# A language-model block on one core: more products on constants early on, and the first input projection re-ordered

## The diff under test

It does three things. TensorE's products on the constant tile become ten at the start, and five more stand between the spreading of the first two blocks' indices and the first look-up. The low part of the first turned block is made in two steps, the first of which waits only for the first of ScalarE's two copies, and both steps now stand before VectorE's subtractions for the last 64 rows of the projection weights (`winr[.., 3, ..]`). TensorE's first two projection outputs are computed with their fifth product put behind the other four of both outputs.

```diff
--- before.py
+++ after.py
@@ -283,7 +283,7 @@
             ld_e2_odd ld_b2 e2_hi e2_split h1b_ready count_made count_copied consts pool_seq dve_seq
             tab_zero win_hi win_zero win_split folded_out m1_zero m1_hi m1_split e1_split e1_last_hi
             e1_last_split b1_hi b1_lo b1_split ddiag_ready dummy_ready tokpos_ready tabs_ready idx_bc_ready bcb_ready
-            onehot_ready h0_ready h0_copied var_ready rstd_half rstd_ready nmr_ready first_u_ready u_ready uT_psum
+            onehot_ready h0_ready h0_copied var_ready rstd_half rstd_ready first_copied win_first nmr_ready first_u_ready u_ready uT_psum
             uT_copied uT_split xbc_psum tap_ready conv_done silu_done z_psum z_copied xtok_psum xtok_copied
             dt_abs dt_exp dt_ready av_ready seg_psum g_psum e_ready wb_ready lm_ready ce_ready mt_ready bw_ready
             y_psum st_psum st_done gated ssq_done ssqe_ready rr_ready gT_psum gT_copied out_psum x1_ready res_ready
@@ -809,7 +809,9 @@
                 if b >= 2:
                     act.wait_ge(s["z_psum"], (b - 1) * TB)
                     act.wait_ge(s["xbc_psum"], (b - 1) * NCT)
-                A.copy(uT[:, b % 2, 0, :], ps[:, 6, :])
+                hi = A.copy(uT[:, b % 2, 0, :], ps[:, 6, :])
+                if b == 0:
+                    hi.then_inc(s["first_copied"], 1)
                 A.copy(uT[0:KB, b % 2, 2, :], ps[0:KB, 7, :]).then_inc(s["uT_copied"], 1)
 
             act.wait_ge(s["consts"], 1)
@@ -1192,8 +1194,13 @@
 
             def u_lo(b):
                 q = b % 2
-                dve.wait_ge(s["uT_copied"], b + 1)
+                if b:
+                    dve.wait_ge(s["uT_copied"], b + 1)
+                else:
+                    dve.wait_ge(s["first_copied"], 1)
                 V.tensor_tensor(uT[:, q, 1, :], ps[:, 6, :], uT[:, q, 0, :].bitcast(F32), ALU.subtract)
+                if b == 0:
+                    dve.wait_ge(s["uT_copied"], 1)
                 V.tensor_tensor(uT[KB:P, q, 2, :], ps[0:KB, 7, :], uT[0:KB, q, 2, :].bitcast(F32), ALU.subtract
                                 ).then_inc(s["uT_split"], 1)
 
@@ -1273,12 +1280,12 @@
             dve.wait_ge(s["win_hi"], 2)
             V.tensor_tensor(winr[:, 1, 0:NE], rawA[:, 0:NE], winr[:, 0, 0:NE].bitcast(F32), ALU.subtract)
             V.scalar_tensor_tensor(winr[:, 1, NE:NW], rawA[:, NE:NW], n1A[:, 0:1], winr[:, 0, NE:NW].bitcast(F32),
-                                   ALU.mult, ALU.subtract)
+                                   ALU.mult, ALU.subtract).then_inc(s["win_first"], 1)
+            u_lo(0)
             V.tensor_tensor(winr[0:KB, 3, 0:NE], rawB[0:KB, 0:NE], winr[0:KB, 2, 0:NE].bitcast(F32), ALU.subtract)
             V.scalar_tensor_tensor(winr[0:KB, 3, NE:NW], rawB[0:KB, NE:NW], n1B[0:KB, 0:1],
                                    winr[0:KB, 2, NE:NW].bitcast(F32), ALU.mult, ALU.subtract
                                    ).then_inc(s["win_split"], 1)
-            u_lo(0)
             first_stats(1)
             one_hot(3)
             first_stats(2)
@@ -1616,8 +1623,11 @@
                 return last
 
             pe.wait_ge(s["consts"], 1)
-            for _ in range(8):
-                mm(ps[:, 7, :], pick[:, 0, :], pick[:].rearrange("p b t -> p (b t)"))
+            def warm(n):
+                for _ in range(n):
+                    mm(ps[:, 7, :], pick[:, 0, :], pick[:].rearrange("p b t -> p (b t)"))
+
+            warm(10)
             pe.wait_ge(s["tokpos_ready"], 1)
 
             def bc_index(b):
@@ -1646,6 +1656,7 @@
 
             bc_index(0)
             bc_index(1)
+            warm(5)
             pe.wait_ge(s["tabs_ready"], 1)
             look_up(0)
             bc_index(2)
@@ -1707,8 +1718,21 @@
             pe.wait_ge(s["consts"], 2)
             turn_u(0)
             look_up(2)
-            pe.wait_ge(s["win_split"], 1)
+            pe.wait_ge(s["win_first"], 1)
             pe.wait_ge(s["win_zero"], 1)
+
+            def first_xbc():
+
+                pe.wait_ge(s["uT_split"], 1)
+                for n in range(2):
+                    w = slice(XBC0 + n * P, XBC0 + (n + 1) * P)
+                    for i, (x, y) in enumerate(((0, 0), (0, 1), (1, 0), (2, 2))):
+                        mm(ps[:, n, :], winr[:, x, w], uT[:, 0, y, :], start=(i == 0), stop=False)
+                pe.wait_ge(s["win_split"], 1)
+                for n in range(2):
+                    w = slice(XBC0 + n * P, XBC0 + (n + 1) * P)
+                    mm(ps[:, n, :], winr[:, 3, w], uT[:, 0, 2, :], start=False).then_inc(s["xbc_psum"], 1)
+
             def seg(b):
 
                 pe.wait_ge(s["av_ready"], b + 1)
@@ -1779,8 +1803,7 @@
                 mm(ps[:, 3, 0:NE], ones[0:KB, :], rawB[0:KB, 0:NE], start=False).then_inc(s["wg_psum"], 1)
 
             sum_gate()
-            project_xbc(0)
-            project_xbc(1)
+            first_xbc()
             look_up(NB - 1)
             pe.wait_ge(s["h0_copied"], 2 * NB)
             project_z(0)
```

## The computation

```python
def _rmsnorm(x, w):
    return x * jax.lax.rsqrt(jnp.mean(x * x, -1, keepdims=True) + EPS) * w
...
def _mamba2(u, in_proj_W, conv_w, conv_b, dt_bias, A_log, D, ssm_norm_w, out_proj_W):
    zxbcdt = u @ in_proj_W
    z = zxbcdt[..., :D_INNER]
    xBC = zxbcdt[..., D_INNER:D_INNER + CONV_DIM]
    dt = jax.nn.softplus(zxbcdt[..., -NHEADS:] + dt_bias)
    xBC = jax.nn.silu(_causal_dwconv(xBC, conv_w, conv_b))
...
    y = _ssd_scan(xh, dt, A, Bm, Cm) + xh * D[None, None, :, None]
    y = y.reshape(y.shape[0], y.shape[1], D_INNER)
    y = _rmsnorm(y * jax.nn.silu(z), ssm_norm_w)
    return y @ out_proj_W
...
h = _L0_tok_ref(x, L0_tok_row_emb_W, L0_tok_col_emb_W)
h = h + _L0_attn_ref(_layernorm(h, axis=-1), L0_attn_norm1_w, L0_attn_in_proj_W, ...)
h = h + _L0_ffn_ref(_layernorm(h, axis=-1), L0_ffn_Wg, L0_ffn_bg, L0_ffn_W1, ...)
```

## The kernel as it stood

| | us |
|---|---|
| median of 3 runs | 303.59 |
| lowest, highest | 303.35, 304.06 |
| profiled execution, its own time | 303.57 |
| profiled execution, span | 301.8 |
| PE busy | 273.9 (91%) |
| DVE busy | 212.1 (70%) |
| ACT busy | 169.4 (56%) |
| POOL busy | 160.4 (53%) |

### Its profile

One profiled execution on the slowest core, in us unless ns is written; L12 is line 12 of the kernel. 1 busy time (PEld: TensorE's weight loads), 2 busy tenths in 40 slices (PEclk: granted clock), 3 DMA queues, 4 the chain that ended last, 5 costly groups with the idle time before them and its releaser, 6 DMA issues.

```text
span 301.8 us, 5861 instructions
## 1 busy us (share of the span) xinstructions
PE 273.9 (91%) x1638; PEld 232.4 (77%) x1639; DVE 212.1 (70%) x602; ACT 169.4 (56%) x352; POOL 160.4 (53%) x204
## 2 busy tenths in 40 slices
PE   5768999889989999998999999979799999999991
PEld 1557887768656877678998989779689899999980
DVE  7699999967995867621576899956988755445541
ACT  1463879997769557579516763404234435544530
POOL 8327999999999522466460060604428342343333
PEclk9999999999999999999999999999989999999998
DMA  4293000000000003020445340222217523222110
GB/s 120 39 247 109 2 1 1 2 0 0 0 2 0 1 3 105 1 78 29 106 111 152 82 150 34 89 74 66 79 42 211 142 74 79 66 56 69 47 52 0
DMA packets 18299, 19.02 MB, mean 63 GB/s; under 512 B 5658, under 2 KB 15383, under 8 KB 18210
## 3 DMA queue, kind: packets, MB, share of 16 engines
q1 hardware_dynamic: 16338, 13.96, 18.2%
q0 software_dynamic: 1936, 4.76, 4.2%
HBM read 13.75 MB, written 6.04 MB: 66 GB/s over the span
## 4 chain that ended last, share of the span: by engine, by line
PE 38%; issue 10%; DVE 8%; POOL 4%; ACT 2%; DMA 2%; SPq 0%; ACTq 0%; DVEq 0%; POOLq 0%
PE ps L1607 32%; PE ps L1966 3%; POOL sorted_rows L704 2%; PE ps L1746 1%; DMA acc<-sorted_rows 1%; POOL r L696 1%; DVE hidT L1554 1%; DMA sorted_rows<-xB,posi 1%; PE ps L1855 1%; ACT xB L910 1%; DVE e1r L1454 1%; DVE begins L1429 1%; PE ps L1856 1%; DVE G L1380 1%; ACT BCz L899 0%
## 5 line engine op out<-in xcount | busy, mean ns | idle before, releaser
L1204 DVE SCALAR_TENSOR_TENSOR acc<-ps,convw,acc 128x511 f32<-128x511 f32 (+2 forms) x60 | 44.3, 747 | 4.2 <-ACT acc L851 2.6
L1607 PE MATMUL ps<-e1r,rT 128*128 (+1 forms) x190 | 38.1, 347 | 1.0 <-issue 0.5
L1607 PE MATMUL ps<-e,hidT 128*128 x228 | 37.3, 312 | 0.1
L1607 PEld LDWEIGHTS ps<-e1r,rT 128*128 128x128 f32 (+1 forms) x190 | 30.8, 192 | 5.9 <-issue 1.5
L1607 PEld LDWEIGHTS ps<-e,hidT 128*128 128x128 f32 x228 | 33.3, 191 | 1.0 <-issue 0.9
L1607 PE MATMUL ps<-m,xch 128*128 128x196 f32 x192 | 33.5, 331 | 0.7 <-ACT xch L1019 0.7
L1607 PEld LDWEIGHTS ps<-m,xch 128*128 128x128 f32 x192 | 31.6, 190 | 1.3 <-ACT xch L1019 1.1
L1023 ACT CAST rT<-ps 128x128 fp32r<-128x128 f32 x19 | 5.1, 266 | 46.7 <-PE ps L1856 46.7
L1607 PE MATMUL ps<-rT,m1r 128*128 128x512 f32 x120 | 29.9, 402 | 0.0
L779 POOL DMA_INDIRECT out_h<-acc,ids x19 | 18.9, 995 | 19.3 <-DVE acc L1568 18.8
L1607 PE MATMUL ps<-uT,winr 128*128 128x512 f32 x100 | 27.2, 403 | 0.7 <-DVE uT L1197 0.6
(11 more groups left out here) (266 smaller groups left out, 652.5 us busy)
## 6 DMA issues: line engine op xcount, KB each, us to landing
BCz<-in_L_ffn_W SPq DMA_DIRECT2D x4, 576.0 KB, 5.8
acc<-sorted_rows SPq DMA_DIRECT2D x19, 98.0 KB, 2.1
acc<-sorted_rows SPq DMA_DIRECT2D x19, 96.0 KB, 2.0
stg<-in_L_ffn_W SPq DMA_DIRECT2D x4, 384.0 KB, 3.5
stg<-in_L_ffn_W SPq DMA_DIRECT2D x8, 192.0 KB, 4.2
sorted_rows<-sorted_rows SPq DMA_DIRECT2D x4, 194.0 KB, 3.3
m<-in_L_attn_mlp_W SPq DMA_DIRECT2D x1, 576.0 KB, 5.7
stg<-in_L_attn_mlp_W SPq DMA_DIRECT2D x1, 384.0 KB, 4.7
```

Of the source, the lines that this page charges most:

```text
L1204: ins = V.scalar_tensor_tensor(acc[:, n % 4, d:S], ps[:, n % 3, 0:S - d], convw[:, n % NCT, k:k + 1], acc[:, n % 4, d:S], ALU.mult, ALU.add)
L1607: return T.matmul(o, l, r, start=start, stop=stop)
```

## Expected

From 14 us VectorE was taken to set the pace, 9.75 us busy between 20 and 30 us. Clock gain and VectorE gap, -1.28 + 0.57 = -0.7 us, passed on to the end, gave 302.9 us, range 302.2 to 304.2 us.

## Measured

Run time stayed within half a per cent, up by 0.35%.

| | before | after |
|---|---|---|
| median of 20 runs each, us | 303.31 | 304.49 |
| lowest to highest, us | 302.38 to 304.46 | 303.16 to 305.56 |
| ratio, 95% interval | | 1.0035 (1.0021 to 1.0050) |
| profiled execution, its own time, us | 303.57 | 304.35 |
| profiled execution, span, us | 301.8 | 302.6 |

The changed kernel is slower by 0.35%, about 1.2 us.

The account below looks back on a forecast made before the run.

Parts of the forecast that it names:

- The gain from TensorE's clock: TensorE, first look-up: products filling both pauses bring 2.4 GHz before it starts, returning up to 1.28 us.
- The cost of the five products: TensorE, before the first look-up: if run slowly, 2.2 us in a pause of 1.77 us, costing about 0.4 us.
- The gap on VectorE: VectorE, before the last weight subtraction: the low part's subtraction waits for ScalarE's first copy until 20.37 us, costing about 0.57 us.
- TensorE's earlier start is worth nothing: TensorE's products start some 0.6 us earlier, but VectorE does statistics next and gains nothing from that.
- its strongest other side: Clock does not rise sooner; gap and longer pause fill add up to 0.57 + 0.4, for 304.5 us; slower with 0.16.

## Looking back

### Why the prediction was wrong, and what the time is made of

The measured outcome is a loss of 0.35% (1.0021 to 1.0050), 304.49 us against 303.31 us. Its main cause is the place of the low part of the turned tile on VectorE, ahead of a weight subtraction that was ready, where VectorE waits for ScalarE. With this low part put back behind the last weight subtraction, and the rest of the change left in, the kernel took 303.48 us beside 303.77 us for the kernel before (ratio 0.9988, 0.9971 to 1.0005); the new order alone, without the added products, took 304.58 us beside 303.68 us (ratio 1.0031).

**The gain from TensorE's clock: the step that failed.** The prediction took for granted that products in both pauses would bring TensorE to 2.4 GHz before the first look-up, and booked 1.28 us for it, although it had itself written "up to 1.28 us". All five profiles with the added products have the first look-up (36 products) at 3.06 us, the lower level, like all three without them (2.91 to 3.04 us); at 2.4 GHz it takes 1.70 us. So the clock returned nothing there. Closing the pauses altogether did not help either: with ten products between instead of five, TensorE worked from 2.47 to 13.10 us with hardly a pause, and the look-up behind still took 3.06 us. The rise to 2.4 GHz came at about 13.5 us or about 23 us in one and the same program: the kernel before had its second look-up at 1.70 us in one profile and 3.06 us in another. With the products in, it came at about 14, 16, 23, 24 and 24 us. The prediction had one profile of the kernel before, and took the rise at 13.5 us in it for a property of the program that the pauses ahead of the look-up set.

The granted clock in the windows reads 1.00 in these stretches at either level; the level is seen only in the durations. The Trainium skill, "TensorE: Matmul & The Clock Gate", section "Part 1: The HAM clock gate", says that the point of the rise changes from run to run with the phase at which the kernel's first matmul falls. The traces agree that it changes; they don't show why. The page gives ±0.5 us for that spread; here it is about 10 us, and the measurement decides.

**The cost of the five products: right, but left out of the sum.** They were priced at about 0.4 us if they ran slowly, and the sum counted on the clock instead. They did run slowly. At like levels the second block's statistics start 0.31 us later (late rise) and 0.37 us later (early rise). In time, the products alone gave a ratio of 1.0013 (0.9993 to 1.0033), too wide to tell this from nothing. With ten products between instead of five the look-up starts 2.43 us later and the kernel takes 2.3 us longer (306.06 us against 303.77 us), which shows that such a delay is passed on.

**The gap on VectorE: right at one level, too small at the other.** It was put at 0.57 us, from the row in which VectorE would have to wait for ScalarE's first copy. With the clock up it was 0.59 us and moved what follows by 0.63 us. With the clock down the transposes before that copy are slower (0.42 us instead of 0.27 us for the last one), the gap is 1.47 us where the old order waits 0.68 us, and what follows moves by 24.33 - 23.53 = 0.80 us. The weight subtraction used to fill this wait, wholly with the clock up and but for 0.68 us with it down.

**TensorE's earlier start is worth nothing: right.** With the order alone its ten products start 0.65 us sooner, and it then waits 1.73 us instead of 0.46 us for VectorE's next one-hot tiles.

**The sum.** With the early rise the order costs 0.63 us and the products 0.37 us, together 1.00 us at the start of the second block's statistics. With the late rise they cost 0.80 and 0.31 us, together 1.11 us. The timed difference is 1.2 us (0.6 to 1.5 by the interval). The prediction named this case as its strongest other side, the gap and the slow products without an earlier clock, at 304.5 us, and gave any loss over 0.2% a chance of 0.16. That this hits the measured 304.49 us so closely is in part luck: the sum started from 303.59 us, the median of three runs, and twenty runs of the same kernel gave 303.31 us. The profiled pair shows 1.94 us of delay at the front: the late rise, worth 0.83 us by the two profiles of before, and the 1.11 us of the change. At the end it shows only 0.8 us; two transfers were 0.57 us faster in one of them, and the rest of what was regained is not traced.

**Open.** Whether the added products change how often the rise is early: three of five profiles with them are late, one of three without. These are too few to say. Why the kernel with the low part put back came out slightly under the kernel before, rather than 0.3 us over it, is not explained beyond its interval, which reaches 1.0005. Putting it back took away 0.47% or about 1.4 us in time, more than the 0.63 to 0.80 us that the gap costs in the traces; the two intervals of about ±0.5 us each leave room for the smaller figure, but no run shows the size more closely. That the place of the low part is the cause is shown; its exact share is not.

### What to carry to other kernels

On an engine that has no slack, don't place an operation that must wait ahead of one that is ready, even if it lets another engine start sooner: ask first what that engine waits for next. Price products that only keep TensorE busy at its lower level, and let them end inside the pause: five of them, 2.34 us in a pause of 1.77 us, moved what follows by 0.31 to 0.37 us here. Before a forecast books a gain on the clock, a second profile of the same kernel shows whether the rise belongs to the program or to the execution.

### What was unexpected of the hardware

- TensorE stayed at 1.2 GHz for over 20 us of nearly unbroken work in the changed kernel, from 2.46 to about 23.7 us, with its granted clock shown as 1.00. The rise came at 23 to 24 us in four of the eight profiles, one of them of the kernel before with its pauses, and at 13.5 to 16 us in the others.
- Late in the kernel the granted clock does show a fall, again in some executions only. Behind a wait of 1.73 us for VectorE, at 223.45 us, ten products took 3.08 us in the second profile of the kernel before, with a granted clock of 0.75 from 225 to 230 us. In the changed kernel the same ten took 2.02 us behind a wait of 1.60 us, with a granted clock of 1.00. Four of the eight profiles have such a fall between 217 and 230 us. It adds up to about 1 us to these products, so a comparison of single spans has to look here too. How often it comes in the timed runs of either kernel is not known.
- The same load of 128 token rows from DRAM took 3.12 us in one profile and 2.67 us in another, and the scatter before it 2.72 and 2.60 us, so that single spans differ by more than half a microsecond from transfers alone.
